# A four-layer graph network: record making moved behind the first sort, a shared eviction and wider transfers in the spreads, window words read under the one-hots, more late records

## The diff under test

- The five parts of edge records, and what VectorE computes of layer 2's weights, come after the source sort instead of ahead of it; the attention terms are split so that the gather's table is ready first.
- `LATE_ITERS` goes from 17 to 24: `collect` has 80 iterations instead of 87, and layer 2 has 96 rounds of late gathers instead of 68. Edge loads that come after iteration 80 wait for the late stores that they need.
- In layer 1's spread VectorE evicts one of the two PSUM banks of a step, ScalarE the other.
- A spread's chunk rows lie in DRAM so that a partition's two chunks are neighbours: one run of 1,632 bytes in layer 1 (two of 816 before), and 1,536 in layer 3 (two of 768). Chunk numbers are reordered to match. Keys are loaded for four steps at once, 4,096 bytes a partition instead of four times 1,024.
- In the collections the packed window word is read after the next one-hot is issued; in attention the one-hot for two steps ahead is issued at the head of the step. `prob` moves to PSUM.

```diff
@@ -39,7 +39,7 @@
...
 NT = NG * TILES_PER_GROUP
-LATE_ITERS = 17
+LATE_ITERS = 24
@@ -283,7 +284,6 @@
...
         logit = sb("logit", [P, TPS, HEADS])
-        prob = sb("prob", [P, TPS, HEADS])
@@ -339,6 +339,7 @@
...
         row_key_in = [dsts[:, 256 * s:256 * (s + 1)].bitcast(U8) for s in range(KEYS)]
+        row_keys_in = [dsts[:, 256 * SLOTS * r:256 * SLOTS * (r + 1)].bitcast(U8) for r in range(RING)]
@@ -354,6 +355,7 @@
...
         bank = [banks[:, b, :] for b in range(8)]
+        prob = bank[7][:, P:P + TPS * HEADS].rearrange("p (t h) -> p t h", t=TPS)
@@ -394,10 +396,11 @@
...
         nbr_sent = sem("nbr_sent")
-        row_key_landed = [sem(f"row_key_landed{s}") for s in range(KEYS)]
+        row_key_landed = [sem(f"row_key_landed{r}") for r in range(RING)]
...
         spread_read = sem("spread_read")
+        spread_half = sem("spread_half")
@@ -554,22 +557,24 @@
...
-                rows_v = rows.rearrange("(g p) c -> p g c", p=P)
-                def key_load(n, s):
-                    sp.dma_start(row_key_in[s], keys[bass.ds(n, 1), :].to_broadcast([P, XGPS * XGROUP])).then_inc(row_key_landed[s], 16)
+                rows_v = rows.rearrange("(n p g) c -> p n g c", p=P, g=XGPS)
+                keys_v = keys.rearrange("(m b) c -> m (b c)", b=SLOTS)
+                def key_load(m, r):
+                    sp.dma_start(row_keys_in[r], keys_v[bass.ds(m, 1), :].to_broadcast([P, SLOTS * XGPS * XGROUP])).then_inc(row_key_landed[r], 16)
...
                     n = i * KEYS + s
-                    if not final:
+                    if not final and s % SLOTS == SLOTS - 1:
                         sp.wait_ge(spread_hot, n + (k * XSTEPS + SLOTS + 1))
-                        key_load(n + KEYS, s)
+                        key_load(i * RING + (RING + s // SLOTS), s // SLOTS)
                     sp.wait_ge(spread_read, n + (k * XSTEPS + 3))
-                    sp.dma_start(rows_v[:, bass.ds(n * XGPS, XGPS), :], chunk_rows(s % SLOTS, c)).then_inc(spread_out[s % SLOTS], 16)
-                for s in range(KEYS):
-                    sp.wait_ge(spread_hot, k * XSTEPS + (SLOTS - KEYS + s + 1))
-                    key_load(s, s)
+                    sp.dma_start(rows_v[:, bass.ds(n, 1), :, :],
+                                 chunk_rows(s % SLOTS, c).rearrange("p (a g) c -> p a g c", a=1)).then_inc(spread_out[s % SLOTS], 16)
+                for r in range(RING):
+                    sp.wait_ge(spread_hot, k * XSTEPS + (SLOTS - KEYS + (r + 1) * SLOTS))
+                    key_load(r, r)
@@ -593,10 +598,18 @@
...
-            def edge_round(i, late_store, late_load, first=False):
+            def edge_round(i, late_store, late_load, first=False, late_step=None):
...
+                    if late_step is not None:
+                        due = late_step * 16 + 16 * (EARLY_ITERS + s + 1)
+                        if not isinstance(i, int):
+                            sp.to_reg(due)
+                            sp.to_reg(i * SLOTS + (BASE[PASS_L2] + s + 1 - SLOTS))
+                            sp.to_reg(i * (SLOTS * TPS) + s * TPS)
+                        for slot in range(SLOTS):
+                            sp.wait_ge(rec_out[slot], due)
@@ -610,13 +623,13 @@
...
                 edge_round(0, False, True, True)
-                with sp.Fori(1, LATE_ROUNDS) as i:
+                with sp.Fori(1, EARLY_ITERS) as i:
                     edge_round(i, True, True)
-                edge_round(LATE_ROUNDS, True, False)
-                for s in range(SLOTS):
-                    sp.wait_ge(rec_out[s], 16 * (EARLY_ITERS + LATE_ROUNDS))
+                with sp.Fori(EARLY_ITERS, LATE_ROUNDS) as i:
+                    edge_round(i, True, True, late_step=i * SLOTS - EARLY_ITERS * SLOTS)
+                edge_round(LATE_ROUNDS, True, False, late_step=(LATE_ROUNDS - EARLY_ITERS) * SLOTS)
                 with sp.Fori(LATE_ROUNDS + 1, ITERS) as i:
-                    edge_round(i, False, False)
+                    edge_round(i, False, False, late_step=i * SLOTS - EARLY_ITERS * SLOTS)
@@ -874,6 +887,10 @@
...
+            act.wait_ge(rows_ended, 1)
+            with nc.allow_non_contiguous_dma(reason="one key per row"):
+                act.dma_start(prev_key[1:P, :], sortB[0:P - 1, M - 1:M].bitcast(I32)).then_inc(prev_in, 16)
@@ -885,10 +902,6 @@
...
-            act.wait_ge(rows_ended, 1)
-            with nc.allow_non_contiguous_dma(reason="one key per row"):
-                act.dma_start(prev_key[1:P, :], sortB[0:P - 1, M - 1:M].bitcast(I32)).then_inc(prev_in, 16)
@@ -979,10 +992,11 @@
...
                 c3 = 3 * c
-                rows_v = rows.rearrange("(g p) c -> p g c", p=P)
-                def key_load(n, s):
-                    act.dma_start(row_key_in[s], keys[bass.ds(n, 1), :].to_broadcast([P, XGPS * XGROUP])).then_inc(row_key_landed[s], 16)
+                rows_v = rows.rearrange("(n p g) c -> p n g c", p=P, g=XGPS)
+                keys_v = keys.rearrange("(m b) c -> m (b c)", b=SLOTS)
+                def key_load(m, r):
+                    act.dma_start(row_keys_in[r], keys_v[bass.ds(m, 1), :].to_broadcast([P, SLOTS * XGPS * XGROUP])).then_inc(row_key_landed[r], 16)
@@ -990,18 +1004,21 @@
...
                         act.wait_ge(spread_out[slot], i * (16 * KEYS // SLOTS) + 16 * (s // SLOTS + k * XITERS))
-                    s_.copy(chunk_rows(slot, c), banks[:, 2 * (s % 2):2 * (s % 2) + 2, 0:CHUNK_EDGES * c3]).then_inc(spread_read, 1)
                     if k:
+                        s_.copy(chunk_rows(slot, c), banks[:, 2 * (s % 2):2 * (s % 2) + 2, 0:CHUNK_EDGES * c3]).then_inc(spread_read, 1)
                         return
+                    s_.copy(chunk_rows(slot, c)[:, 0, :], bank[2 * (s % 2)][:, 0:CHUNK_EDGES * c3]).then_inc(spread_read, 1)
                     act.wait_ge(spread_read, n + (k * XSTEPS + 3))
-                    act.dma_start(rows_v[:, bass.ds(n * XGPS, XGPS), :], chunk_rows(slot, c)).then_inc(spread_out[slot], 16)
-                    if not final:
+                    act.wait_ge(spread_half, n + 1)
+                    act.dma_start(rows_v[:, bass.ds(n, 1), :, :],
+                                  chunk_rows(slot, c).rearrange("p (a g) c -> p a g c", a=1)).then_inc(spread_out[slot], 16)
+                    if not final and s % SLOTS == SLOTS - 1:
                         act.wait_ge(spread_hot, n + (k * XSTEPS + SLOTS + 1))
-                        key_load(n + KEYS, s)
+                        key_load(i * RING + (RING + s // SLOTS), s // SLOTS)
                 if k == 0:
-                    for s in range(KEYS):
-                        key_load(s, s)
+                    for r in range(RING):
+                        key_load(r, r)
@@ -1928,7 +1945,17 @@
...
                 dve.drain()
-                v.tensor_scalar(numbers[:, :], got, float(CHUNKS - 1), None, ALU.min)
+                v.tensor_scalar(got, got, float(CHUNKS - 1), None, ALU.min)
+                dve.drain()
+                wide = numbers.shape[1]
+                low, high = [sortA[:, b * wide:(b + 1) * wide].bitcast(I32) for b in range(2)]
+                v.tensor_scalar(low, got, P - 1, 1, ALU.bitwise_and, ALU.logical_shift_left)
+                v.tensor_scalar(high, got, CHUNK_MASK - (XGPS * P - 1), None, ALU.bitwise_and)
+                v.tensor_scalar(numbers[:, :], got, 7, XGPS - 1, ALU.logical_shift_right, ALU.bitwise_and)
+                dve.drain()
+                v.tensor_tensor(low, low, high, ALU.bitwise_or)
+                dve.drain()
+                v.tensor_tensor(numbers[:, :], numbers[:, :], low, ALU.bitwise_or)
@@ -1949,6 +1976,22 @@
...
+            t0 = tab(C0)
+            sq = acc[:, 0:W * F].rearrange("p (w c) -> p w c", c=F)
+            def node_terms(k, terms):
+                for h in range(HEADS):
+                    v.tensor_tensor(sq, x[:, :, :], row(vrow[:, k, h, :]), ALU.mult)
+                    dve.drain()
+                    v.tensor_reduce(terms(h), sq, AX.X, ALU.add)
+                    dve.drain()
+            node_terms(1, lambda h: t0[:, :, F + 1 + h])
+            v.tensor_copy(t0[:, :, 0:F], x[:, :, :])
+            v.memset(t0[:, :, F:F + 1], 1.0).then_inc(tab_ready, 1)
+            source_list()
@@ -1997,21 +2040,7 @@
...
-            t0 = tab(C0)
-            sq = acc[:, 0:W * F].rearrange("p (w c) -> p w c", c=F)
-            for k in range(2):
-                for h in range(HEADS):
-                    v.tensor_tensor(sq, x[:, :, :], row(vrow[:, k, h, :]), ALU.mult)
-                    dve.drain()
-                    dst = asrc[:, :, h] if k == 0 else t0[:, :, F + 1 + h]
-                    v.tensor_reduce(dst, sq, AX.X, ALU.add)
-                    dve.drain()
-            v.tensor_copy(t0[:, :, 0:F], x[:, :, :])
-            v.memset(t0[:, :, F:F + 1], 1.0).then_inc(tab_ready, 1)
-            source_list()
+            node_terms(0, lambda h: asrc[:, :, h])
@@ -2165,6 +2194,9 @@
...
                 n = i * SLOTS + s
```

(42 more changed lines are left out.)

## The program it belongs to

```python
# layer 0: four-head attention over the edges, segments by src
e = leaky_relu(a_src[:, src] + a_dst[:, dst] + fc_b, 0.2)
e = exp(e - segment_max(e, src)[src]); att = e / segment_sum(e, src)[src]
agg = segment_sum(att[:, :, None] * hp[:, dst, :], src); out0 = agg.mean(heads) + bias
# layer 1: masked ratio, w = dis[src] * dis[dst]
spmm = lambda v: segment_sum(w[:, None] * v[dst], src)
out1 = (spmm(ones) * spmm(mask * x) / spmm(mask)) @ W.T + b
# layer 2: radial network and tensor product, segments by dst
R = relu(edge_weight @ w1 + b1) @ w2 + b2;  Y = spherical_harmonics(edge_attr_3)
out2 = zeros.at[dst].add(couple(R, Y, features[src]))
# layer 3: two GCN convolutions with self loops
h = relu(gcn_conv(x, W1, b1, row, col)); h = relu(gcn_conv(h, W2, b2, row, col))
x = layernorm(x + out_k)     # after each layer k
```

## Where the time went without the edit

| what | value |
|---|---|
| time, median of 3 (range) | 21507.76 us (21500.81 to 21515.23) |
| profiled execution's own time | 21519.93 us |
| span of the profiled execution | 21518.1 us |
| VectorE busy | 17102.3 us (79%) |
| GpSimd busy | 13547.2 us (63%) |
| TensorE matmul busy | 9845.9 us (46%) |
| ScalarE busy | 6135.6 us (29%) |
| DMA, mean over the span | 51 GB/s |

### Its profile

The page is one execution under the profiler, slowest core; times in us unless marked ns, Lnnn a source line. Parts: engine busy times, 40 slices in busy tenths (PEclk is TensorE's granted clock), DMA queues, the critical chain, the costliest instruction groups (busy, mean ns, idle before and its releaser), DMA issues.

```text
span 21518.1 us, 294290 instructions
## 1 busy us (share of the span) xinstructions
PE 9845.9 (46%) x63545; PEld 7430.4 (35%) x63546; DVE 17102.3 (79%) x24806; ACT 6135.6 (29%) x13901; POOL 13547.2 (63%) x14067
## 2 busy tenths in 40 slices
PE   0024001101137777441336877777777765335432
PEld 0023000001136666330224555555555544224321
DVE  8999999999988888432667999999999975664666
ACT  0000333333312222330003444444444444003300
POOL 0038777777737777777775777777766631770376
PEclk9755555555569898555557888888888865555555
DMA  2013444444411111682331111111100057236524
GB/s 50 0 13 24 32 34 32 33 30 32 31 40 35 35 35 35 125 165 41 80 78 17 12 12 12 12 12 12 12 11 11 11 91 215 74 73 154 175 75 67
DMA packets 2058710, 1096.04 MB, mean 51 GB/s; under 512 B 1209979, under 2 KB 2010204, under 8 KB 2057180
## 3 DMA queue, kind: packets, MB, share of 16 engines
q0 software_dynamic: 454272, 412.11, 17.5%
q1 hardware_dynamic: 1286524, 431.12, 8.4%
q10 hardware_dynamic: 317792, 251.53, 4.9%
HBM read 700.94 MB, written 391.12 MB: 51 GB/s over the span
## 4 chain that ended last, share of the span: by engine, by line
DVE 40%; DVEq 20%; POOL 14%; issue 12%; PE 7%; DMA 4%; SPq 1%; ACT 1%; POOLq 0%; ACTq 0%
POOL pay L738 14%; DVEq L2425 10%; DVE arena L1733 6%; DVE arena L1732 6%; DVE srcs L2420 5%; DVE hot L2133 4%; DVEq L2138 3%; DVE red L2426 3%; PE banks L1388 3%; DMA spread<-srcs 2%; DVE arena L1705 2%; DVE arena L2144 2%; DVE arena L1550 2%; PE banks L1176 1%; DVE srcs L2415 1%
## 5 line engine op out<-in xcount | busy, mean ns | idle before, releaser
L772 POOL DMA_INDIRECT gat<-tab,nbr x3328 | 3476.8, 1045 | 2338.5 <-DMA nbr<-nbr_src 1324.4
L794 POOL DMA_INDIRECT srcs<-spread,nbx x2808 | 2653.8, 945 | 2547.7 <-DMA nbx<-from_src 1438.8
L772 POOL DMA_INDIRECT gat<-tab,pay x3328 | 3171.6, 953 | 1083.9 <-issue 868.4
L738 POOL DMA_INDIRECT pay<-records,nbr x2784 | 3040.7, 1092 | 1177.6 <-issue 848.1
L1388 PE MATMUL banks<-w2rows,dsts 128*128 128x384 f32 x6656 | 3197.3, 616 | 934.0 <-DVE srcs L2420 747.2
L2426 DVE TENSOR_REDUCE red<-srcs 128x80 f32<-128x1280 f32 x1664 | 2474.0, 1487 | 151.7
L899 ACT COPY banks<-arena 128x1024 f32<-128x1024 f32 (+1 forms) x1508 | 1324.8, 880 | 4329.9 <-DVE arena L1715 2287.4
L1247 PE MATMUL banks<-srcs,hot 128*128 128x96 bf16 (+1 forms) x11232 | 1169.0, 280 | 2985.9 <-DVE hot L2133 2364.5
L1176 PE MATMUL banks<-ident,arena 128*128 128x128 f32 x2240 | 435.3, 382 | 4406.9 <-DVE arena L1733 2803.7
L2144 DVE TENSOR_TENSOR arena<-arena,banks 128x96 f32 (+2 forms) x4472 | 1208.4, 270 | 1357.4 <-issue 907.3
L1247 PEld LDWEIGHTS banks<-srcs,hot 128*128 128x128 bf16 x11232 | 871.9, 136 | 3283.1 <-DVE hot L2133 2251.8
(11 more groups left out here) (386 smaller groups left out, 20377.2 us busy)
## 6 DMA issues: line engine op xcount, KB each, us to landing
spread<-srcs SPq DMA_DIRECT2D x936, 192.0 KB
dsts<-key_rows SPq DMA_DIRECT2D x936, 128.0 KB
spread<-srcs ACTq DMA_DIRECT2D x468, 204.0 KB
staged<-gat SPq DMA_DIRECT2D x416, 148.0 KB, 1.8
gat<-staged ACTq DMA_DIRECT2D x416, 148.0 KB
dsts<-key_rows ACTq DMA_DIRECT2D x468, 128.0 KB
gat<-tab,nbr POOLq DMA_INDIRECT x3328
gat<-tab,pay POOLq DMA_INDIRECT x3328, 2.4
```

The lines of the kernel that those rows point to most:

```text
L738: pool.indirect_dma_start(out=pay[:, s, t, :], out_offset=None, in_=records, in_offset=bass.IndirectOffsetOnAxis(ap=nbr[:, s, t:t + 1], ax ...
L772: pool.indirect_dma_start(out=gatv(s, GC[pas])[:, t, :], out_offset=None, in_=TAB[pas], in_offset=bass.IndirectOffsetOnAxis(ap=row, axis=0 ...
L794: pool.indirect_dma_start(out=chunk_rows(s, c)[:, q, :], out_offset=None, in_=rows, in_offset=bass.IndirectOffsetOnAxis(ap=nbx[:, r, s * X ...
```

## Timing with the edit

Faster: a run takes 3.7% less time than it did.

The changed kernel takes 20704.08 us (20696.37 to 20712.03), 0.9629 of the kernel before (95% interval 0.9618 to 0.9639). The kernel before took 21502.45 us as the median of all its runs in this comparison, so the gain is 798 us; the forecast was 20820 us, 116 us above what was measured.

| stage (between first and last starts) | before, us | after, us | gained |
|---|---|---|---|
| last record gather (position in the span) | 10087.1 | 9501.6 | 585.5 |
| layer 1's collection | 1240.1 | 1189.7 | 50.4 |
| layer 2 | 6031.9 | 6036.1 | -4.2 |
| layer 3's two spreads | 601.4, 597.5 | 571.1, 566.4 | 61.4 |
| layer 3's two collections | 1268.0, 1246.4 | 1199.5, 1200.0 | 114.9 |

The account below looks back on a forecast made before the run. The prediction took record gathers to bound the start of layer 1's collection, GpSimd the collections and store waits layer 3's spreads: 290 + 240 + 180 - 25 = 685 us off, 20820 us, 8 in 10 between 20620 and 21060.

Parts of the forecast that it names:

- the 25 for the moved records: Whole kernel: longer load waits of VectorE beside the gathers and extra operations on chunk numbers add 25 us.
- attention's changes are worth nothing: Attention before layer 1's collection: the earlier one-hot gains nothing by itself, since record gathers end last, 345 us behind the spread.
- 224 at 1.30 us, 290 us: Record gathers before layer 1's collection: seven iterations of 32 leave the chain, at 1.30 us each, giving 290 us.
- a little more: Record gathers leaving the chain: they give slightly more than 290 us where they run slower beside attention; no size given.
- Late gathers are free in layer 2: Layer 2: the gathers moved there cost nothing, VectorE being busy 501.5 us of 538 with them and 501.2 without.
- The halved eviction is worth nothing: Layer 1's spread: ScalarE's halved eviction gains nothing by itself, since the spread already ends 345 us ahead of the gathers.
- Words under the one-hots: Three collections of about 1,200 us: reading words later gains 8%, some 240 us, capped by GpSimd's 68.4 us wait for TensorE.
- Layer 3's spreads: Layer 3's two spreads, about 600 us each: larger store pieces cut ScalarE's wait for stores, 180 us taken.
- the ceiling: Layer 3's two spreads: ScalarE's 155.5 us of 550 waiting for stores limits the gain to 340 us for both.

## Review

### Why the forecast was right in its direction and 116 us too high in its time

**The main cause.** The record gathers on GpSimd set when layer 1's collection may start, and their end moved from 10087 to 9502 us: 585.5 of the 811 us. Two things did that, about half each. Seven iterations of 32 gathers left this chain for layer 2: with 17 late iterations put back the kernel was 297 us slower and the last gather started 271 us later. And each gather beside attention got shorter, from 1117 to 946 ns, as attention's exponentials `prob` moved from SBUF to PSUM: with prob alone put back the gather took 1089 ns and the kernel was 256 us slower; with only attention's part of the change (`prob` in PSUM, the one-hot issued at the head of the step) in the kernel before, that kernel was 284 us faster and its last gather started 286 us earlier. The product `msg`, in which VectorE multiplies the gathered rows by `prob`, is what lengthened them: in us 6400 to 8500 of the kernel before all 369 gathers that start while it runs take over 1.0 us (1.64 on average) and end 0.82 us after it, and none of the other 1109 takes over 0.96. With `prob` in PSUM 374 gathers start within the product and none takes over 0.96 us.

**The total is near by luck.** The stages gained 808 us where the terms added up to 685. The record gathers' end gave 585.5 us where 290, less the 25 for the moved records, were counted: 320 too few. The collections gave 165 where 240 were counted and layer 3's spreads 61 where 180 were: 193 too many together. Layer 2 lost 4. The errors cancel in part, and three of the forecast's terms were off by a quarter or more.

**The step that failed: attention's changes are worth nothing, as the spread behind them already ends 345 us ahead.** The forecast held this of the shared eviction and of attention's changes alike. For attention it looked only at what it does to VectorE's and ScalarE's end, and sized the record gathers by their count alone: 224 at 1.30 us, 290 us. That they might run slower beside attention it named in half a sentence, as "a little more" for the 224, and it never asked whether the change would make the others faster. The stretch chosen for the 1.30 us (us 9500 to 10087) lay mostly behind the spread's last store at 9737.5, and from 9750 on no gather took over 953 ns. Beside attention a gather took 1117 + 305 = 1422 ns, and the trace of before showed that: 1478 gathers in 2,100 us, while the median of single ones stayed at 944 ns. A mean of 1117 above a median of 944 says that some gathers wait for something, one is as long as 1,984 ns, and the neighbour whose operand the change moved was `msg`, 1,252 ns long in each step, with both inputs in SBUF. The missing term is 286 us, what the attention part alone took off the gathers' end.

A rule bears on it. By the Trainium skill, page "SBUF — State Buffer", section "SBUF: two separate sides", VectorE and GpSimd share one pair of SBUF ports under an exclusive lock, and a VectorE operation with two SBUF inputs contends with a GpSimd operation that reads SBUF. The trace agrees: with one input of the product moved to PSUM the gathers' mean fell to 946 ns and their maximum in the stretch from 1,984 to 958, with the product itself at 1,247 ns instead of 1,252. In the kernel before the gathers waited for the product and not the product for them: it took 1,248 to 1,254 ns each time, also in the 277 cases where a gather had begun ahead of it and was still running. That the two meet at these ports, and at no other resource of the two engines, no run here shows by itself.

**Late gathers are free in layer 2: right.** It lasts 6031.9 us before, 6036.1 after, and 6031.7 with 17 late iterations in the changed kernel. VectorE is busy 93% of a window with late gathers and of one without.

**The halved eviction is worth nothing: nearly right, for a reason that nobody had worked out.** The gathers' end moved forward by 585 us and so past the 345 us of slack that the forecast relied on (350 by the starts of the last store and the last gather). With the spread's old 985 us from its new start at about 8740 it would have ended near 9725, over 220 us behind the gathers, an estimate from those rows. What kept it off the path was chiefly the wider transfers of rows and keys: with ScalarE evicting both banks, the spread still took only 776 us, ended at 9515, and the kernel was 34 us slower, an amount inside the intervals; in the traces the gathers' end and the first chunk gather came 37 us later.

**Words under the one-hots, 240 us forecast, capped by GpSimd: right mechanism, size off.** The three collections gained 165 us; with the words put back first the kernel was 191 us slower. The forecast took all of GpSimd's 68.4 us of waiting for TensorE in 900 us as recoverable, 8%, and made 240 us of it, where 8% of three stages of 1,240 to 1,268 us would be 300. These were 88 waits, and each holds the gap of about 0.3 us that follows any gather, 27 us together, so 41 us or 4.6% were to be had there; the stages gained 4.1%, 5.4% and 3.7%. After the change VectorE waits for products, and the stage runs at GpSimd's 0.95 + 0.3 us a gather.

**Layer 3's spreads, 180 us forecast: too much, 61 came.** ScalarE's wait for stores, 155.5 us in 550, was called the ceiling and over half of it taken. Over both whole spreads that wait did fall by the 180 us, from 326.6 to 146.0, but ScalarE's wait for TensorE rose from 150.8 to 298.9: in this ring, one-hot, products, eviction and store are coupled over two PSUM pairs, and removing one wait exposes the next. The DMA engines had little room either: they moved 254 GB/s at 84% busy before and 268 GB/s at 81% after, in stretches of some 400 us; whether that is what holds the stores, no run tests. And it was the key loads, four steps in one, that gave most: with them alone undone the spreads went back from 571 and 566 to 592 and 593 us. The page "DMA: Bandwidth & Descriptors" of the Trainium skill advises to coalesce many small transfers into one large transfer, in its section "Rules for kernel authors". The loads of this kernel went from 128 KB to 512 KB each, and the 48 us that came of it agree with the advice in direction.

**Records moved behind the first sort and the operations on chunk numbers, 25 us added: about right, as far as the traces show.** The segment maximum's first copy starts at 6003.8 instead of 5986.9, 17 us later; no run undoes this part alone. The neighbour gathers start 190 us earlier (1189 instead of 1379), and this is worth nothing: GpSimd then waits 493.8 us instead of 329.5 for the list that the record gathers read.

### What to carry to other kernels

When a change moves an operand between SBUF and PSUM, ask which other engine the reading instruction disturbs: its own time may not move (1,252 to 1,247 ns) while a neighbour on the critical chain gains 15% an instruction. A mean well above the median of an instruction that always does the same work is the sign to look for; the timeline then shows beside which instruction the long ones start. And a rate for a sum must be taken from the stretch that the sum is about. A wait named in a ring of coupled engines is a ceiling, not a forecast: look up how much of it is a fixed gap that stays, and who waits next.

### What the runs showed of the hardware that was not expected

- An indirect DMA issued by GpSimd took 1,117 ns on average beside attention with both inputs of VectorE's 1,056-column product in SBUF, and 946 ns with one of them in PSUM; the gap after each stayed at 0.305 us. Only gathers that started within the product were longer, and they ended 0.82 us after its end; the product was never longer.
- In layer 1's spread the same gathers took 1,128 ns while ScalarE evicted both banks (488.30 us for 433, us 8760 to 9380) and 1,055 ns with VectorE evicting one of them (481.18 us for 456), though VectorE then did more work. In the same stretch of the kernel before, the 147 gathers that start within a one-hot (VectorE, SBUF to SBUF, 0.75 us) all take over 1.0 us and end 0.82 us after it, and of the 48 that overlap none, none takes over 0.95. Why more one-hots in the same time cost each gather less is open.
- Loading the same keys in 117 transfers instead of 468 shortened layer 1's spread from 795 to 674 us and layer 3's from 593 to about 569.
